# Three-fold rows packed by field, context matmuls first, and tile 0's sources by chunks

## What was changed

- `thrice_sb` (128 x 16 x 117) is new: the rows three times, with fields innermost, so that a transpose reads 117 elements in one piece (before, `rows_sb` held the three copies, and a transpose read them 16 elements apart). ScalarE writes it in two halves of 8 dimensions; for tile 0 VectorE writes the second.
- The context matmuls, with four banks in turn, are PE's first work, and their loads are issued among the first.
- The ten-deep look-ups of tile 1, and the sum of `w0`, come behind the turns of tile 0.
- Tile 0's sources of the first half come in two chunks of 512 columns (22 transfers), as all transfers on the queue of SyncE.
- Tile 1 is turned in chunk 2 of tile 0; the other tiles as before.

The diff, with one line of context:

```diff
...
         ids_sb = sb("ids_sb", [BT, TILES, F], i32)
-        rows_sb = [sb(f"rows_sb{p}", [BT, ROWS, D]) for p in range(2)]
+        rows_sb = [sb(f"rows_sb{p}", [BT, F, D]) for p in range(2)]
+        thrice_sb = sb("thrice_sb", [BT, D, ROWS])
...
         last_m2_ps = [h1t_ps[i].rearrange("p g h -> p (g h)") for i in range(2)]
+        given_ps = last_m2_ps + [gram_ps[:, 2, :], gram_ps[:, 3, :]]
...
         source_loaded = [[sem(f"source_loaded{h}_{r}") for r in range(len(LOADS))] for h in range(2)]
+        first_loaded = [sem(f"first_loaded{r}") for r in range(len(LOADS))]
...
-            return c == 1 and t + 1 < TILES
+            return c == (2 if t == 0 else 1) and t + 1 < TILES
...
+            def bring_chunk(c, j, g, shift):
+                cols = slice(CHUNK * c, CHUNK * (c + 1))
+                r = 0 if j == 1 else 1 if j < SOURCES else 2
+                sp.dma_start(source_sb[F * g:F * (g + 1), 0, j - 1, cols], x_sb[0][shift:shift + F, cols])\
+                  .then_inc((first_loaded, source_loaded[0])[c][r], 16)
...
             load_first_ids(0)
+            for to, of in ((ctx_sb, ctx_t), (wt1c_sb, w_top1c)):
+                sp.dma_start(to[:], of).then_inc(ctx_loaded, 16)
             load_first_hot_ids(0)
+            sp.dma_start(bt1_sb[:, :], b_top1).then_inc(ctx_loaded, 16)
...
               .then_inc(ids_loaded, 16)
-            for to, of in ((wt1c_sb, w_top1c), (bt1_sb, b_top1), (ctx_sb, ctx_t)):
-                sp.dma_start(to[:], of).then_inc(ctx_loaded, 16)
...
-            bring_sources(0, 0)
+            sp.wait_ge(turned_copied, LOTS)
+            for c in range(2):
+                for j in range(1, SOURCES):
+                    for g in range(3):
+                        bring_chunk(c, j, g, SHIFTS[g][j])
+                for g in range(2):
+                    bring_chunk(c, SOURCES, g, LAST[g])
...
             for t in range(HOT_EARLY, TILES):
-                pool.wait_ge(turned, LOTS * (t - 1))
+                pool.wait_ge(rows_tripled, 2 * (t - 1))
...
-            def triple_rows(t):
-                act.wait_ge(gathered[t % 2], gathers(t))
-                act.wait_ge(hot_summed, hot_count(t))
-                if t >= 2:
-                    act.wait_ge(turned, LOTS * (t - 1))
-                once = rows_sb[t % 2][:, 0:F, :].rearrange("p f d -> p (f d)").rearrange("p (g x) -> p g x", g=1)
-                act.activation(rows_sb[t % 2][:, F:ROWS, :].rearrange("p (g f) d -> p g (f d)", g=2),
-                               once.to_broadcast([BT, 2, F * D]), ACT.Copy).then_inc(rows_tripled, 1)
+            def triple_rows(t, half):
+                if half == 0:
+                    act.wait_ge(gathered[t % 2], gathers(t))
+                    act.wait_ge(hot_summed, hot_count(t))
+                    if t >= 1:
+                        act.wait_ge(turned, LOTS * t)
+                dims = slice(D // 2 * half, D // 2 * (half + 1))
+                once = rows_sb[t % 2][:, :, dims].rearrange("p (g f) d -> p d g f", g=1)
+                act.activation(thrice_sb[:, dims, :].rearrange("p d (g f) -> p d g f", g=3),
+                               once.to_broadcast([BT, D // 2, 3, F]), ACT.Copy).then_inc(rows_tripled, 1)
...
                 act.wait_ge(given_ready, 2 * m + half + 1)
-                act.activation(given_m1[:, m, BATCH // 2 * half:BATCH // 2 * (half + 1)], last_m2_ps[half],
+                act.activation(given_m1[:, m, BATCH // 2 * half:BATCH // 2 * (half + 1)], given_ps[2 * (m % 2) + half],
...
             act.wait_ge(numbers_loaded, 16)
+            act.wait_ge(ctx_loaded, 16 * 3)
             for t in range(HOT_EARLY):
+                for m in range(M1 // 128 // 2):
+                    for half in range(2):
+                        copy_given(M1 // 128 // 2 * t + m, half)
...
                 measure(first_near[t], HOT, HOT_FIRST, 1)
-            act.wait_ge(ctx_loaded, 16 * 3)
-            for m in range(M1 // 128):
-                for half in range(2):
-                    copy_given(m, half)
-            triple_rows(0)
+            triple_rows(0, 0)
...
                 if lot_slots(t, c + 1):
-                    triple_rows(t + 1)
+                    triple_rows(t + 1, 0)
+                    triple_rows(t + 1, 1)
...
                     k, many = RUNS[r]
-                    if c % 2 == 0 and r in (0, 1, 4):
+                    if r in (0, 1, 4) and (c % 2 == 0 or n == 1):
                         load = (0, 1, 4).index(r)
-                        dve.wait_ge(source_loaded[h][load], 16 * LOADS[load] * (t + 1))
+                        dve.wait_ge(first_loaded[load] if n == 0 else source_loaded[h][load],
+                                    16 * LOADS[load] * (t + 1))
...
                 if t >= 2 and low == 0:
-                    dve.wait_ge(turned, LOTS * (t - 1))
+                    dve.wait_ge(rows_tripled, 2 * (t - 1))
...
-            dve.wait_ge(numbers_loaded, 16)
-            for t in range(HOT_EARLY):
-                done = len(groups_first) * t
+            def first_eight(t):
...
                 for i in range(len(HOT_GROUPS)):
-                    pick8_rows(t, i, done + i + 1, first_ps[i])
+                    pick8_rows(t, i, len(groups_first) * t + i + 1, first_ps[i])
+            def first_ten(t):
                 for i, (low, high) in enumerate(FIRST_GROUPS):
-                    count = done + len(HOT_GROUPS) + i + 1
+                    count = len(groups_first) * t + len(HOT_GROUPS) + i + 1
...
+            dve.wait_ge(numbers_loaded, 16)
+            first_eight(0)
+            first_ten(0)
+            first_eight(1)
+            dve.wait_ge(gathered[0], gathers(0))
+            dve.wait_ge(hot_summed, hot_count(0))
+            dve.tensor_copy(thrice_sb[:, D // 2:D, :].rearrange("p d (g f) -> p d g f", g=3),
+                            rows_sb[0][:, :, D // 2:D].rearrange("p (g f) d -> p d g f", g=1)
+                            .to_broadcast([BT, D // 2, 3, F])).then_inc(rows_tripled, 1)
+            for lot in range(LOTS // 2, LOTS):
+                dve.wait_ge(turned, lot + 1)
+                dve.tensor_copy(x_sb[0][:, :].rearrange("p (b d) -> p b d", d=D)[:, :, LOT * lot:LOT * (lot + 1)],
+                                first_turned_ps[lot][0:ROWS, :].rearrange("p (d b) -> p b d", d=LOT))\
+                   .then_inc(turned_copied, 1)
+            first_ten(1)
...
                .then_inc(w0_ready, 1)
-            for lot in range(LOTS // 2, LOTS):
-                dve.wait_ge(turned, lot + 1)
-                dve.tensor_copy(x_sb[0][:, :].rearrange("p (b d) -> p b d", d=D)[:, :, LOT * lot:LOT * (lot + 1)],
-                                first_turned_ps[lot][0:ROWS, :].rearrange("p (d b) -> p b d", d=LOT))\
-                   .then_inc(turned_copied, 1)
...
             def turn_lot(t, lot, bank):
-                if lot == 0:
-                    pe.wait_ge(rows_tripled, t + 1)
+                if lot % (LOTS // 2) == 0:
+                    pe.wait_ge(rows_tripled, 2 * t + (2 if t == 0 else 1 + lot // (LOTS // 2)))
                 for i in range(LOT):
-                    last = pe.transpose(bank[0:ROWS, i * BT:(i + 1) * BT], rows_sb[t % 2][:, :, LOT * lot + i],
+                    last = pe.transpose(bank[0:ROWS, i * BT:(i + 1) * BT], thrice_sb[:, LOT * lot + i, :],
...
-            for t in range(HOT_EARLY):
+            def first_eight(t):
...
+            def first_ten(t):
...
                 for half in range(2):
-                    if m >= 1:
-                        pe.wait_ge(given_copied, 2 * m + half - 1)
-                    pe.matmul(last_m2_ps[half], wt1c_sb[:, 128 * m:128 * (m + 1)],
+                    if m >= 2:
+                        pe.wait_ge(given_copied, 2 * (m - 2) + half + 1)
+                    pe.matmul(given_ps[2 * (m % 2) + half], wt1c_sb[:, 128 * m:128 * (m + 1)],
...
                       .then_inc(given_ready, 1)
+            first_eight(0)
             pe.wait_ge(given_copied, 2 * (M1 // 128))
+            first_ten(0)
+            first_eight(1)
...
                 turn_lot(0, lot, first_turned_ps[lot])
+            first_ten(1)
```

## The computation

```python
e = jnp.stack([tbl_0[ids[:, 0]], ..., tbl_38[ids[:, 38]]], axis=1)      # (1024, 39, 16)
x0 = h = e
for W in (W0, W1):                                                       # (128, 39 * Hk, 1)
    Wr = W[:, :, 0].reshape(128, 39, Hk)
    h = jnp.einsum('bfd,bqd,hfq->bhd', x0, h, Wr)
    outs.append(h)
z = jnp.sum(jnp.concatenate(outs, axis=1), axis=2)                       # (1024, 256)
h = jnp.concatenate([z, dense_ctx], axis=1)                              # (1024, 272)
h = jnp.maximum(h @ W_top1 + b_top1, 0.0)
h = jnp.maximum(h @ W_top2 + b_top2, 0.0)
y = h @ W_top3
```

## Where the time went without the edit

| what | value |
| --- | --- |
| median of 3 runs | 462.63 us (461.55 to 463.4) |
| the profiled execution | 462.62 us, span 460.8 us |
| PE busy | 425.0 us, 92% |
| VectorE, ScalarE, GpSimd busy | 199.9, 121.1, 237.7 us |

### Its profile

One profiled execution on the slowest core, in us unless ns is written; L12 is line 12 of the kernel. 1 busy time (PEld: TensorE's weight loads), 2 busy tenths in 40 slices (PEclk: granted clock), 3 DMA queues, 4 the chain that ended last, 5 costly groups with the idle time before them and its releaser, 6 DMA issues.

```text
span 460.8 us, 9549 instructions
## 1 busy us (share of the span) xinstructions
PE 425.0 (92%) x4192; PEld 405.5 (88%) x4192; DVE 199.9 (43%) x279; ACT 121.1 (26%) x172; POOL 237.7 (52%) x220
## 2 busy tenths in 40 slices
PE   0697079999999999999999999999999999999988
PEld 0664079999999999999999999999999999999977
DVE  1880083476045813564237604580446324532200
ACT  3224004321233213321432123321332133203211
POOL 6777787787778777777378736786000000000000
PEclk9985559999999999999999999999999999999989
DMA  7940563463046302642066204630263006400000
GB/s 262 367 129 7 138 162 83 114 166 103 8 98 165 121 7 54 165 108 63 4 155 165 64 6 103 163 114 7 54 168 88 2 7 170 133 1 1 1 0 2
DMA packets 20268, 42.99 MB, mean 93 GB/s; under 512 B 7825, under 2 KB 11409, under 8 KB 19842
## 3 DMA queue, kind: packets, MB, share of 16 engines
q1 hardware_dynamic: 13314, 40.59, 30.9%
q0 software_dynamic: 6912, 1.78, 3.9%
HBM read 14.23 MB, written 0.00 MB: 31 GB/s over the span
## 4 chain that ended last, share of the span: by engine, by line
PE 90%; SPq 2%; DMA 1%; ACT 1%; DVE 0%; issue 0%
PE h1t_ps L570 46%; PE top_ps L594 16%; PE gram_ps L584 7%; PE work_ps L648 5%; PE work_ps L667 3%; PE top_ps L611 3%; PE h1t_ps L696 2%; PE work_ps L659 2%; SPq L215 2%; PE top_ps L604 1%; PE top_ps L603 1%; DMA source_sb<-x_sb 1%; PE top_ps L618 1%; PE gram_ps L687 0%; PE h1t_ps L648 0%; PE h1t_ps L634 0%
## 5 line engine op out<-in xcount | busy, mean ns | idle before, releaser
L270 POOL DMA_INDIRECT rows_sb<-tbl,ids_sb x216 | 237.5, 1100 | 82.3 <-issue 64.9
L570 PE MATMUL h1t_ps<-w_sb,prods 117*128 117x128 f32 (+1 forms) x1792 | 222.1, 280 | 13.7 <-DVE prods L437 13.7
L570 PEld LDWEIGHTS h1t_ps<-w_sb,prods 117*128 117x128 f32 (+1 forms) x1792 | 210.8, 194 | 17.7 <-issue 10.0
L437 DVE TENSOR_TENSOR prods<-source_sb,x_sb 117x512 f32<-117x512 f32 x64 | 58.8, 954 | 65.0 <-PE h1t_ps L570 50.0
L594 PE MATMUL top_ps<-gram,w_sb 128*128 128x128 f32 x624 | 72.7, 279 | 1.4 <-ACT gram L301 1.4
L594 PEld LDWEIGHTS top_ps<-gram,w_sb 128*128 128x128 f32 x624 | 71.9, 196 | 1.5 <-ACT gram L301 1.5
L437 DVE TENSOR_TENSOR prods<-source_sb 117x1024 f32<-117x1024 f32 x64 | 58.2, 950 | 0.0
L301 ACT ACTIVATE gram<-gram_ps 128x1280 f32<-128x1280 f32 x32 | 39.6, 1237 | 55.3 <-PE gram_ps L584 55.3
L290 ACT ACTIVATE h1t_sb<-h1t_ps 128x512 f32<-128x512 f32 x32 | 19.1, 597 | 123.5 <-PE h1t_ps L570 123.5
L460 DVE TENSOR_TENSOR m_sb<-top_ps,given_m 128x512 f32<-128x512 f32 x7 | 4.8, 691 | 75.1 <-PE top_ps L604 75.1
L584 PE MATMUL gram_ps<-spread,h1t_sb 32*128 32x80 f32 x1024 | 36.3, 278 | 0.7 <-ACT h1t_sb L290 0.7
(11 more groups left out here) (61 smaller groups left out, 248.6 us busy)
## 6 DMA issues: line engine op xcount, KB each, us to landing
source_sb<-x_sb SPq DMA_DIRECT2D x176, 156.0 KB
hot_near<-hot_ids SPq DMA_DIRECT2D x6, 640.0 KB, 4.2
rows_sb<-tbl,ids_sb POOLq DMA_INDIRECT x216
w_sb<-w SPq DMA_DIRECT2D x1, 2496.0 KB, 12.8
prods<-hot_ids SPq DMA_DIRECT2D x2, 1152.0 KB, 8.6
hot_tab_sb<-hot_tab SPq DMA_DIRECT2D x1, 644.0 KB, 8.1
hot_tab_sb<-hot_tab SPq DMA_DIRECT2D x1, 640.0 KB, 7.4
wt1z_sb<-w_top1z SPq DMA_DIRECT2D x1, 512.0 KB
```

The source lines that it names most:

```text
L270: pool.indirect_dma_start(rows_sb[t % 2][:, f, :], None, tables[f], bass.IndirectOffsetOnAxis(ap=ids_sb[:, t, f:f + 1], axis=0)).then_inc( ...
L437: dve.tensor_tensor(to[0:ROWS, k:k + many, :], part[0:ROWS, low:low + many, :], one.to_broadcast([ROWS, many, CHUNK]), ALU.mult).then_inc( ...
L570: last = pe.matmul(h1t_ps[n % 2][:, g, :], at, w0_sb[0:rows_of(k), k, :], start=(k == 0), stop=(k == NP - 1))
```

## A guess before measuring

PE was taken to bound the kernel from about 60 us, and a serial chain before that. From 462.6 us, 9.8 for packed rows and 13 for the start came off, 1 went back: 441, predicted 440.5, range 434 to 448.

## Measured

Slower: a run takes 1.3% more time than it did.

The changed kernel takes 468.96 us (median, 467.0 to 469.38) against 462.4 us (461.55 to 463.4) for the kernel before in the same comparison: a ratio of 1.0133, 95% interval 1.0097 to 1.0168. It is slower by 6.6 us where 22 us of gain were forecast. The profiled execution took 469.01 us, with a span of 467.2.

The account below looks back on a forecast made before the run.

Parts of the forecast that it names:

- the new start: Start of the kernel: context work first, turns before tile 1's ten-deep look-ups, chunked sources; PE's stream 13 us earlier.
- Turning tile 1 later only moves PE work: Tile 1's turn, put later within tile 0: claimed only to shift PE work, with no term in the sum.
- Later chunks' sources may cost PE 1 us: Tile 0's source copies after the first chunk: more issues, claimed to cost PE 1 us of the start's gain.
- Tripling can begin when the gathers have landed, x complete at 37.5: Tile 0's start: tripling from about 32.5 us, not 40.6; x complete at about 37.5, not 46.4: 9 us earlier.
- a stream from 47 us: PE's first full run of products: 9.5 us after x with chunked sources, so from 47 us, not 60.1.
- 0.45 us per lot and not 0.80: Four transposes per lot, tiles 1 to 7: packed row operand saves 0.35 us in each of 28 lots, 9.8 us.
- The two tripling copies on ScalarE have slack: Steady part: ScalarE's two copies that triple the rows were claimed to have slack; no cost in the sum.
- a way to the other side: Context loads and copies delay the start over 20 us, transposes stay at 0.20 us: about 466 us; slower given 0.02.

## Looking back

### Why the prediction was wrong

The forecast was 440.5 us (434 to 448), 22 us faster; measured were 468.96 against 462.4. The main cause is the later turn of tile 1, which the forecast dismissed in one sentence: with that part alone undone the changed kernel took 448.9 us. Even so it was 8.4 us above the forecast, since the new start gained 3.8 us where 12 were forecast (13 less 1). (PE's stream is its run of `layer1` matmuls; a lot is four transposes.)

- **"Turning tile 1 later only moves PE work": wrong, and the main cause.** Between the last turned lot and the first full run of products of that tile stand nine source copies, issued one after the other by one queue, most of them 0.78 us apart, and 4.6 us from the last issue to its landing: 12.2 us (93.6 to 105.8 us of the changed kernel's span). With the turn in chunk 1 PE has two chunks of work to cover them, about 15 us; in chunk 2 it has one, about 7.7 us. PE waited 5.75 us and then ran at half the clock until 118 us. With this one part undone the changed kernel took 20.1 us less. Done alone in the kernel before, it cost 11.5 us (474.9 against 463.4).
- **"Later chunks' sources may cost PE 1 us": the term was mis-sized.** Half the bytes hardly made an issue shorter: 22 transfers took 17.45 us to issue, 0.79 each, where 11 of full size took 10.47 (most single issues 0.74 in both). The second half's copies were therefore issued until 74.1 us and not 67.0 (the end with half tiles in place of the chunks). With the turns of tile 1 moved out of chunk 1 as well, PE had nothing to cover that: it idled 2.4 us between 75.1 and 78.2 us (2.02 and 0.42) and ran at half the clock until 88 us. With half tiles, and the turn still late, the kernel took 463.8 us (5.1 less, its runs from 460.6 to 467.4); with the early turn the chunks gain 3.1 us (448.9 against 452.0). So the two parts hurt each other: the late turn costs 11.8 us with half tiles (463.8 against 452.0), and 20.1 with chunks.
- **How the 20 us are made up.** All but some 1.6 us lie ahead of tile 0's second layer. From the start of its stream to tile 0's second layer PE took 66.7 us; with the turn undone, 47.9. Between 60 and 130 us PE idled 9.5 us, against some 1 us with the turn undone: 8.5 us more of waiting. In the stretches 78 to 88 and 107 to 118 us the granted clock was 0.51 and 0.50 (1.2 and not 2.4 GHz) with 19.8 us of PE's work, of which half, 9.9 us, is lost. Together 18.4 of 18.8 us. PE had been busy 0.81 of the 3 us before the first of these stretches, and 0.30 of the 6 before the second. The Trainium skill (TensorE: Matmul & The Clock Gate, section What's actually happening) has it that the throttled state is the default, and that activity releases it; the two stretches agree, with 0.50 and 0.51 right behind idle time and 1.00 once PE had worked for some time.
- **"Tripling can begin when the gathers have landed, x complete at 37.5": wrong for the order that the change makes.** The context matmuls took PE from 8.85 to 22.8 us ahead of the look-ups, which had begun at 11.3 before; x was complete at 46.1, as before the change. The forecast had put that work at nothing in its sum because it stood early. With it moved behind the look-ups, x was complete at 37.7 and the first full run of products began at 46.7, nearly as forecast, but then the same matmuls, at half the clock for most of it, held PE until 54.9, and its stream began at 55.7. That kernel took 459.8 us. So the chain up to the products was sized rightly, and the context work, 12.7 us on PE there and 14 ahead of the look-ups, was left out, though it must stand somewhere. With the turn early and half tiles, the new start gained nothing: 0.9796 of the kernel before, where the packed rows alone came to 0.9802. Whether a stream from 47 us can be had was not tried, nor was VectorE's tripled half ahead of tile 1's eight-deep look-ups.
- **"0.45 us per lot and not 0.80": right.** Lots took 0.44 us; packed rows alone gave 8.9 us (454.55 against 463.4), where 9.8 were forecast. "The two tripling copies on ScalarE have slack" held but for tile 1: there the longer tripling (3.6 us for the two, 1.24 for one before) kept PE waiting for 1.0 us wherever tile 1 is turned in chunk 1. The Trainium skill (SBUF — State Buffer, section Door 1: The DMA port swizzle) says that accesses which go to a new 16-byte line each pay a penalty, so that four float32 is as far as a step is free; the rows agree for the operand at steps of 16 at the full clock: 0.20 us a transpose, 0.11 packed.

The forecast also named a way to the other side, at 466 us, near the 469 measured. That is luck: it wanted transposes that stay at 0.20 us and a start over 20 us late, and neither came.

The sum as it came, in the profiled executions: 3.8 us gained at the start, 8.6 by the packed rows of tiles 2 to 7, 18.9 lost in waits and at half the clock in tiles 0 and 1: 6.4 us slower (6.6 in the medians).

### What to carry to other kernels

Before a producer is moved later, count the chain behind it (its copies, their issues one by one, the last landing) against the PE work that is left to cover it: 12.2 us of copies had 15 us of cover in one place and 7.7 in the other. Price a long wait of PE at its idle time and for the half clock behind it: here waits of 2.4 and 5.75 us each had 10 to 11 us at half the clock behind them (4.4 and 5.5 us lost, half of PE's work there), while a wait of 0.95 us, in the kernel with the turn early, had the granted clock at 1.00 behind it. Work that is moved to the front of a start is not free because PE was idle there: ask what stands behind it on the same engine.

### What was not expected of the hardware

- A transfer of half the size took hardly less to issue: 17.45 us for 22 transfers of 78 KB and 10.47 us for 11 of 156 KB (0.79 and 0.95 us each), with 0.74 us for most single issues of either kind.
- At half the clock the packed operand brought nothing: tile 0's lots took 0.85 to 0.87 us in the kernel before and in the changed one alike (at 0.50 granted clock), and 0.80 against 0.44 us at full clock.
- A granted clock of 1.00 ahead of its first fall is not shown to be full speed. In the changed kernel four context matmuls take 3.62 us in a stretch where it reads 1.00:

```profile
12.00:29.50 17.50, 17.48 (x49) 10.09 (x47) 5.64 (x11) 10.06 (x13) 13.38 (x14) 1.00 0.92 333
```

```profile
12.43 3.62 PE L731 MATMUL gram_ps<-ctx_sb,wt1c_sb 16*128 16x512 f32 x4
```

Four of them take the same 3.62 us at 0.50, from 51.3 us on in the kernel with the context work behind the turns. In the kernel before, all 16 took 10.4 us; as PE's first work they took 14.
